# Block 5's turned rows: loaded from memory instead of turned on TensorE

### Which function is being tuned?

```python
def _L0_gnn_ref(x, evals, evecs, t):          # evecs is adj, 4096 x 4096; x is 4096 x 128
    t_eff = jnp.clip(t[0], 1e-08, None)
    x_spec = jnp.einsum('nk,nc->kc', evecs, x)
    coefs = jnp.exp(-evals * t_eff)[:, None]
    return jnp.einsum('nk,kc->nc', evecs, coefs * x_spec)
x = _layernorm(x + _L0_gnn_ref(x, evals, adj, t), axis=-1)
```

### What was edited?

The own rows of block 5 are put in turned form into `adj_turned` by the host's layout, and come in a load of 1024 KB behind block 5's own-rows load. TensorE's 16 transposes for block 5 are left out. ScalarE and VectorE split from the slot of the ring instead of from PSUM.

```diff
-GIVEN = [6, 7, LAST]
+GIVEN = [5, 6, 7, LAST]
```

### Where does the old version spend its time?

The page is one execution under the profiler, slowest core; times in us unless marked ns, Lnnn a source line. Parts: engine busy times, 40 slices in busy tenths (PEclk is TensorE's granted clock), DMA queues, the critical chain, the costliest instruction groups (busy, mean ns, idle before and its releaser), DMA issues.

```text
span 241.8 us, 3818 instructions; the slowest of 8 cores (239.1 to 241.8 us)
## 1 busy us (share of the span) xinstructions
PE 226.0 (93%) x1108; PEld 186.0 (77%) x1108; DVE 186.9 (77%) x205; ACT 162.1 (67%) x200; POOL 0.7 (0%) x6
## 2 busy tenths in 40 slices
PE   4589899999999999999999999999999999997991
PEld 3479777788777888888888888888888888787960
DVE  1358699678997898879788985996698986679914
ACT  3269486668876796679677783985486974568513
POOL 1000000000000000000000000000000000000000
PEclk9999999999999999999999999999999999999998
DMA  5999999999999999999999999999999999996001
GB/s 106 300 323 317 331 342 323 327 336 327 332 343 327 337 342 337 335 332 339 329 339 327 339 335 342 329 327 337 342 329 328 335 340 313 327 330 220 3 0 45
DMA packets 11395, 72.35 MB, mean 299 GB/s; under 512 B 1520, under 2 KB 1776, under 8 KB 3184
## 3 DMA queue, kind: packets, MB, share of 16 engines
q1 hardware_dynamic: 10944, 71.96, 90.0%
q10 hardware_dynamic: 432, 0.15, 0.2%
HBM read 71.84 MB, written 0.26 MB: 298 GB/s over the span
## 4 chain that ended last, share of the span: by engine, by line
PE 68%; DMA 20%; DVE 4%; ACT 3%; issue 2%; SPq 2%; DVEq 0%; ACTq 0%
DMA raw<-adj 20%; PE y_ps L524 19%; PE y_ps L520 18%; PE y_ps L521 18%; PE o_ps L562 3%; PE turn_ps L545 3%; PE o_ps L566 3%; PE o_ps L563 3%; DVE a_lo L440 2%; ACT a_hi L365 2%; PE yt_ps L555 1%; SPq L334 1%; SPq L333 1%; DVE stats L487 0%; DVE s_sb L457 0%
## 5 line engine op out<-in xcount | busy, mean ns | idle before, releaser
L440 DVE TENSOR_TENSOR a_lo<-raw,a_hi 128x1024 fp32r<-128x1024 f32 (+1 forms) x131 | 151.7, 1195 | 32.8 <-ACT a_hi L365 32.1
L365 ACT ACTIVATE a_hi<-raw 128x1024 fp32r<-128x1024 f32 (+1 forms) x131 | 129.5, 1032 | 44.2 <-DMA raw<-adj 41.0
L520 PE MATMUL y_ps<-a_hi,x_hi 128*128 128x512 f32 (+1 forms) x288 | 107.0, 377 | 5.8 <-ACT a_hi L365 5.8
L521 PE MATMUL y_ps<-a_hi,x_lo 128*128 128x512 f32 (+1 forms) x288 | 104.9, 370 | 0.0
L524 PE MATMUL y_ps<-a_lo,x_hi 128*128 128x512 f32 (+1 forms) x288 | 81.8, 373 | 0.7 <-DVE a_lo L440 0.3
L520 PEld LDWEIGHTS y_ps<-a_hi,x_hi 128*128 128x128 f32 x288 | 55.4, 192 | 16.6 <-issue 8.0
L521 PEld LDWEIGHTS y_ps<-a_hi,x_lo 128*128 128x128 f32 x288 | 55.6, 193 | 8.6
L524 PEld LDWEIGHTS y_ps<-a_lo,x_hi 128*128 128x128 f32 x288 | 51.1, 192 | 12.9 <-issue 4.7
L389 ACT ACTIVATE s_hi<-s_sb 128x512 fp32r<-128x512 f32 (+1 forms) x9 | 5.3, 585 | 18.3 <-DVE s_sb L457 18.3
L445 DVE TENSOR_TENSOR at_lo<-turn_ps,at_hi 128x512 fp32r<-128x512 f32 x22 | 15.0, 683 | 0.0
L562 PE MATMUL o_ps<-at_hi,s_hi 128*128 128x512 f32 x32 | 13.7, 429 | 0.0
(11 more groups left out here) (38 smaller groups left out, 57.0 us busy)
## 6 DMA issues: line engine op xcount, KB each, us to landing
raw<-adj SPq DMA_DIRECT2D x62, 1024.0 KB, 24.0
raw<-adj_turned SPq DMA_DIRECT2D x2, 1024.0 KB, 24.2
raw<-adj SPq DMA_DIRECT2D x2, 512.0 KB, 8.6
raw<-x SPq DMA_DIRECT2D x2, 512.0 KB, 14.7
raw<-adj SPq DMA_DIRECT2D x4, 256.0 KB, 23.2
raw<-x SPq DMA_DIRECT2D x1, 768.0 KB, 8.8
raw<-adj_turned SPq DMA_DIRECT2D x1, 512.0 KB, 22.1
raw<-x SPq DMA_DIRECT2D x1, 256.0 KB, 3.4
```

The lines of the kernel that those rows point to most:

```text
L365: act.activation(split_chunk(a_hi, c), raw_chunk(c), ACT.Copy).then_inc(a_hi_ready, 1)
L440: dve.tensor_tensor(split_chunk(a_lo, c), raw_chunk(c), split_chunk(a_hi, c).bitcast(F32), ALU.subtract).then_inc(a_lo_ready, 1)
L520: pe.matmul(y, x_hi[:, n], hi[:, columns], start=c == FIRST_CHUNK[b] and i == 0, stop=False)
L521: pe.matmul(y, x_lo[:, n], hi[:, columns], start=False, stop=False)
```

### How long did it take before?

| | before |
|---|---|
| time, median of 3 (us) | 239.82 (239.78 to 239.93) |
| span of the profiled execution (us) | 241.8, slowest of 8 cores (239.1 to 241.8) |
| TensorE (PE) busy (us) | 226.0 (93%) |
| VectorE (DVE) busy (us) | 186.9 (77%) |
| ScalarE (ACT) busy (us) | 162.1 (67%) |
| DMA moved | 72.35 MB, mean 299 GB/s |
| chain that ended last | PE 68%, DMA 20% of the span |

### What happened to the run time?

Change in run time: +1.3%.

| | before | after |
|---|---|---|
| time, median (us) | 239.80 (239.75 to 239.93) | 243.56 (242.84 to 244.22) |
| ratio, with its 95% interval | | 1.0132 (1.0102 to 1.0161) |
| DMA moved (MB) | 72.35 | 73.40 |
| TensorE busy (us), profiled execution | 226.0 | 224.0 |

The kernel became 3.8 us slower. The spans of the two profiles must not be set side by side: every execution whose time and spans were both recorded took 1.5 to 1.6 us more than its longest span, so the 241.8 us shown of before stand for an execution of about 243.3 us (an estimate), not of 239.8.

What follows compares the result with a forecast made beforehand. The prediction took the full DMA queue and TensorE as almost level, with later data setting the end. The load's 3.15 us, less a little in the tail, gave 239.8 + 3.0 = 242.8 us, the turns' 1.9 us becoming waiting; range 241.5 to 243.7 us.

Steps and rivals of the forecast that it cites:

- The queue is full, so bytes are time: From 130 to 215 us the 16 DMA engines are busy nearly throughout, at 333 and 327 GB/s, so more bytes mean more time.
- The load costs 3.15 to 3.2 us: Behind block 5's own rows, 1.049 MB more at 327 to 333 GB/s delays everything arriving later by 3.15 to 3.2 us.
- TensorE has no lag left by block 7's end: Near 207 us ScalarE waits 2.19 us for a load; TensorE then stops 0.45 us, so no lag hides a later load.
- The 1.9 us of turns become waiting: Block 5's 16 turns removed save TensorE 4 x 0.47 = 1.9 us, but it only gets there earlier and waits longer.
- A little of the shift is lost in the tail: At the kernel's end, a little of the 3.15 us delay may be lost, so 3.0 us is taken.
- The way to the other side: The extra load fits into the queue's waiting and 1.9 us of turns come off: 237.9 us; chance of faster 0.06.

### Why was the prediction right, and what it had wrong?

The main cause: the 1.049 MB of the extra load go through a DMA queue that has no gap, so every later load lands that much later, and the kernel's end follows its last loads. The load put in alone, read by nothing, with all turns kept, cost 3.25 us (246.37 against 243.12 us on the same chip); two such loads cost 7.22 us (250.67 against 243.45); the change itself cost 3.59 us beside before on one chip, and 3.8 us by the first times.

- *The queue is full, so bytes are time.* Right. The DMA share was 1.00 from 190 to 205 us before and after, and the cost about doubled when the load was doubled. The Trainium skill, in "HBM Reference", section "Specifications (TRN2)", gives about 358 GB/s for each core when both cores that share a memory stream. The traces agree with it as a ceiling: core by core 318 to 348 GB/s in the stretches from 145 to 160 and from 190 to 205 us, before and after. By the page's figure alone the load would be an estimated 2.9 us, inside what was measured for it (1.4 to 4.4 us).
- *The load costs 3.15 to 3.2 us.* It held within the noise. The term was the load's bytes at the mean rate of the queue; measured in time it is 3.25 us alone (2.9 us by the ratio on record, interval 1.4 to 4.4 us) and 3.6 us each for two (3.0 to 4.2 us). The slowest of eight cores sets the time, and their spans lie 1.3 to 5.2 us apart within an execution. Whether a load costs more than its bytes is not settled.
- *TensorE has no lag left by block 7's end, as it stops for 0.45 us at 209.78 us.* (Its lag is how far its work is behind the data that have come.) The row was misread: it is the idle time of a weight load. The matmuls paused for 0.06 us on that core, and on the other seven not at all before 215 us; from 215 to 230 us they paused for 1.3 us in the mean. So the lag was used up, but a little later: with the load alone TensorE idled 2.03 us in the mean from 175 to 215 us, not the full 3.15 us. The conclusion stood all the same, as the kernel's time came 19.8 to 21.1 us after its last load in the traces of before and of every run with a load added or the turns left out.
- *The 1.9 us of turns become waiting.* Right. With the turns left out and no load added, the kernel took 243.97 us against 243.12, a ratio of 1.0023 with 1 in its interval, and TensorE idled 1.48 us in the mean between 200 and 215 us where it had idled 0.01 us. On one chip the load with all turns kept took 246.37 us, and the change with eight spare matmuls put into its wait 246.43 us.
- *A little of the shift is lost in the tail, so 3.0 us.* Not borne out, and too small to be measured. No run shows that the tail gave any of it back, but the interval of the measured ratio, 2.4 to 3.9 us, holds 3.0 us as well as 3.15 us. The measured 243.56 us lie 0.76 us over the 242.8 us forecast and 0.14 us inside the range of 241.5 to 243.7 us; as two of the four executions took 244.2 us, that the median fell inside is partly luck.
- *The way to the other side, that the queue's share is partly waiting and a further load fits in.* Fell: the load alone would then have cost nothing, and it cost 3.25 us.
- *Not foreseen: the clock.* Behind the longer wait some cores show the low granted clock. In the change on one chip, core 5 stood idle 2.2 us before 208 us and then ran from 208 to 212 us at 0.57 of full speed; core 1, after a stop as long, did not (windows views, first core 5, then core 1):

```profile
204.00:208.00 4.00, 1.78 (x7) 0.89 (x7) 1.59 (x3) 1.80 (x3) 0.00 (x0) 1.00 1.01 326
208.00:212.00 4.00, 4.00 (x12) 2.76 (x11) 3.42 (x4) 2.40 (x3) 0.00 (x0) 0.57 1.00 328
...
222.00:226.00 4.00, 4.00 (x36) 4.00 (x34) 4.00 (x6) 3.87 (x7) 0.00 (x0) 1.00 0.70 213
```

```profile
204.00:208.00 4.00, 1.79 (x9) 1.16 (x8) 1.53 (x3) 1.81 (x2) 0.00 (x0) 1.00 0.97 311
208.00:212.00 4.00, 3.84 (x17) 2.86 (x16) 3.29 (x4) 2.21 (x3) 0.00 (x0) 1.00 0.97 315
...
222.00:226.00 4.00, 2.73 (x23) 2.52 (x23) 4.00 (x6) 3.89 (x7) 0.00 (x0) 1.00 0.79 230
```

  What this cost is not settled from core to core. In this execution the six cores with the low clock between 200 and 215 us have spans of 244.45 us in the mean, the two without it 244.55 us; with the load alone the five cores with it have 244.3 us, the three without it 243.0 us. But the cost is there without it: with the eight spare matmuls in the wait, seven of the eight cores, the two longest among them, kept the full clock from 130 to 230 us, and the kernel took 246.43 us, 3.3 us more than before on that chip.

What stays open: the 3.8 us of the first times come from executions of before that left no spans, and the recorded trace after is of an execution with a faster queue (338.0 GB/s between 60 and 210 us, mean of eight cores, where before's trace has 333.8). That the same cause made them rests on the change run beside before on another chip, where the ratio, 1.0140, is nearly the same. A price for each load beyond its bytes, as for the place that it takes in the ring, is not excluded: a load of a quarter of the bytes, with the turns left out, cost 2.5 us (1.5 to 3.1), but it also slowed the queue.

### What carries over to other kernels?

When the DMA queue is full and TensorE nearly so, find out which of the two sets the end of the kernel. Here it was the queue: trading 1.9 us of TensorE's work for 3.15 us of bytes lost the whole of the bytes, and the saved work showed up as a wait. To price a load before making the change, put it in unread: that one run gave most of the answer here. A change that only removes TensorE work can be priced in the same way, and here brought no measurable gain. When a row shows idle time, look whose it is: a pause of the weight loads is not yet a pause of the matmuls.

### What did the runs show of the hardware?

- While a load of 256 KB with 2 KB for each partition came in, the queue fell from 333 to 269 GB/s for 4 us. By an estimate from these rates the load held it about twice as long as its bytes (1.6 against 0.79 us).
- A stop of TensorE of about 2 us was followed on some cores by a low granted clock and on others not: in the change on one chip, core 5, after 2.20 us, read 0.57 from 208 to 212 us, and core 1, after 2.21 us, read 1.00. In the first trace of the change core 2 read 0.50 from 206 to 208 us, the lower of the two levels. The Trainium skill, in "TensorE: Matmul & The Clock Gate", section "What's actually happening", gives the levels as 1.2 and 2.4 GHz.
- The same kernel took 239.8, 243.1 and 243.5 us in three sets of times, a difference as large as the cost read here; what made it is not shown. Ratios taken on one chip were needed to read differences of 1%.
